# The output bias add and the beta add of each token tile on GpSimd, one slot ahead of VectorE

**Profiler page.** The page is one execution under the profiler, slowest core; times in us unless marked ns, Lnnn a source line. Parts: engine busy times, 40 slices in busy tenths (PEclk is TensorE's granted clock), DMA queues, the critical chain, the costliest instruction groups (busy, mean ns, idle before and its releaser), DMA issues.

```text
span 1603.6 us, 23316 instructions; the slowest of 8 cores (1599.6 to 1603.6 us)
## 1 busy us (share of the span) xinstructions
PE 1396.0 (87%) x6830; PEld 668.4 (42%) x6830; DVE 1282.5 (80%) x1638; ACT 1085.1 (68%) x1540; POOL 258.8 (16%) x577
## 2 busy tenths in 40 slices
PE   1897988888877765669999999989999999999987
PEld 0342343333333344434444444446744444444443
DVE  0342499988888889888998988978988988988951
ACT  0442278878888877757867867766867867877752
POOL 3000032223342332100100100100201100110021
PEclk9998899999999887889999999999999999999999
DMA  9986478755667644120111111110111120100111
GB/s 149 217 227 209 157 246 267 249 184 188 211 220 256 227 153 134 58 86 1 53 34 54 54 40 47 53 58 28 54 47 40 54 59 27 53 27 27 53 54 66
DMA packets 65838, 177.36 MB, mean 111 GB/s; under 512 B 4752, under 2 KB 29488, under 8 KB 61616
## 3 DMA queue, kind: packets, MB, share of 16 engines
q1 hardware_dynamic: 39984, 138.11, 26.5%
q0 software_dynamic: 4480, 12.58, 5.0%
q10 hardware_dynamic: 21248, 25.17, 4.4%
HBM read 146.47 MB, written 41.96 MB: 118 GB/s over the span
## 4 chain that ended last, share of the span: by engine, by line
PE 55%; DVE 19%; issue 11%; ACT 6%; DMA 4%; DVEq 3%; POOLq 1%; POOL 0%; ACTq 0%; SPq 0%
PE psy L622 23%; PE psc L597 22%; PE psc L710 2%; DVE hb L969 2%; DVE wt L919 2%; PE psy L721 2%; PE psy L696 2%; DVE xt L921 2%; PE psy L751 2%; DVE qc L930 2%; DVE hb L962 2%; DVEq L931 2%; DMA wks<-wk 2%; DVE wt L908 2%; DVE mxc L841 1%
## 5 line engine op out<-in xcount | busy, mean ns | idle before, releaser
L597 PE MATMUL psc<-xqF,tw 128*128 128x512 bf16 (+1 forms) x2560 | 485.9, 345 | 46.0 <-DVE ub L957 45.5
L622 PE MATMUL psy<-tw,hq 128*128 128x512 fp8e4 x2048 | 469.8, 382 | 0.8 <-ACT hq L1390 0.8
L597 PEld LDWEIGHTS psc<-xqF,tw 128*128 128x128 fp8e4 x2560 | 253.9, 100 | 266.4 <-issue 60.3
L622 PEld LDWEIGHTS psy<-tw,hq 128*128 128x128 f16 x2048 | 201.5, 98 | 240.0 <-issue 8.6
L710 PE MATMUL psc<-xT,GT 128*128 128x512 bf16 x1024 | 243.4, 394 | 57.2 <-ACT junk L1251 56.4
L1341 ACT ACTIVATE hb<-ub,cbcol,cws 128x512 f32<-128x512 f32 x256 | 197.2, 806 | 8.7 <-ACT ub L1319 0.7
L957 DVE TENSOR_TENSOR ub<-psc,f1bc 128x1024 f32<-128x1024 f32 (+1 forms) x160 | 161.5, 1009 | 49.8 <-PE psc L597 44.8
L1354 ACT ACTIVATE hb<-hb 128x1024 f32<-128x1024 f32 x120 | 126.6, 1055 | 102.1 <-DVE hb L969 101.4
L969 DVE SCALAR_TENSOR_TENSOR hb<-ub,cws,hb 128x512 f32<-128x512 f32 x256 | 182.8, 746 | 3.3
L962 DVE SCALAR_TENSOR_TENSOR hb<-ub,cws,hb 128x512 f32<-128x512 f32 x256 | 182.3, 744 | 0.0
L710 PEld LDWEIGHTS psc<-xT,GT 128*128 128x128 bf16 x1024 | 100.3, 101 | 189.3 <-issue 88.1
(11 more groups left out here) (122 smaller groups left out, 1339.3 us busy)
## 6 DMA issues: line engine op xcount, KB each, us to landing
sta<-w1T SPq DMA_DIRECT2D x24, 1024.0 KB, 7.3
sta<-w2T SPq DMA_DIRECT2D x24, 1024.0 KB, 8.4
xt<-x_tm SPq DMA_DIRECT2D x32, 512.0 KB, 6.8
x1s<-wt ACTq DMA_DIRECT2D x32, 512.0 KB, 3.1
rb<-x1s SPq DMA_DIRECT2D x32, 512.0 KB, 3.4
y<-rb SPq DMA_DIRECT2D x32, 512.0 KB, 2.8
xT<-x_fm POOLq DMA_DIRECT2D x16, 512.0 KB, 54.1
stb<-w1T SPq DMA_DIRECT2D x8, 1024.0 KB, 9.9
```

The source lines that it names most:

```text
L597: mm = t.matmul(psp[n % 2][:, a * 512:a * 512 + w], tw1[:, dc * H + c * 128:dc * H + c * 128 + 128], xqF[:, base:base + w], start=(dc == 0 ...
L622: return t.matmul(bank[:], hq[:, c * TT + sq * 128:c * TT + sq * 128 + 128], tw2[:, c * D + h * DH:c * D + (h + 1) * DH], start=False, sto ...
```

**Old kernel.**

- median of 3 runs: 1605.52 us (1604.44 to 1734.36)
- profiled execution: 1605.15 us, its span 1603.6 us
- spans of the 8 cores: 1599.6 to 1603.6 us
- busy: TensorE (PE): 1396.0 us, 87%
- busy: VectorE (DVE): 1282.5 us, 80%
- busy: ScalarE (ACT): 1085.1 us, 68%
- busy: GpSimd (POOL): 258.8 us, 16%
- chain that ended last: PE 55%, DVE 19%, issue 11%, ACT 6%, DMA 4%, DVEq 3%, POOLq 1%

**Task.**

```python
x: (16, 2048, 1024)  w_qkv: (3072, 1024)  w_fc: (1024, 1024)  w1: (4096, 1024)  w2: (1024, 4096)
qkv = einsum('bsd,ed->bse', x, w_qkv);  q, k, v = split(qkv, 3)
att = softmax(einsum('bqd,bkd->bqk', q, k) / sqrt(1024))
y = einsum('bqk,bvd->bqd', att, v)      # sums v over its own tokens: a factor per query times one row
y = einsum('bqd,ed->bqe', y, w_fc) + b_fc
h = x + y
a = (h - mean(h)) * rsqrt(var(h) + 1e-5) * gamma + beta
x1 = layernorm(x + a)
f = bit_linear(silu(depthwise_conv1d(bit_linear(x1, w1))), w2)
return layernorm(x1 + f)
```

**Patch.** GpSimd gets a new function, `add_rows(p)`: it adds the bias row to the token tile, into `wt`, and then the beta row to the token tile in place. It calls it for tile 0 ahead of its loop and for tile p + 1 between its two `layer_stats` of tile p. Both adds go from VectorE's program. The second residual there waits as before on the semaphore of the beta add, now GpSimd's, and on a new one for the gamma pass ahead of it.

```diff
@@ -281,6 +281,7 @@
     m_mm, mev_v, mev_a = sem("m_mm"), sem("mev_v"), sem("mev_a")
     g_mm, g_ev = sem("g_mm"), sem("g_ev")
     s_mm, negm_ev, exp_ev = sem("s_mm"), sem("negm_ev"), sem("exp_ev")
+    gm_ev = sem("gm_ev")
     wd_ev, we_ev, fac_ev = sem("wd_ev"), sem("we_ev"), sem("fac_ev")
     xs_v, xs_a = sem("xs_v"), sem("xs_a")
     v_mm, vrow_ev, vt_mm, vcol_ev = sem("v_mm"), sem("vrow_ev"), sem("vt_mm"), sem("vcol_ev")
@@ -544,8 +545,25 @@
                 g.tensor_tensor(out=L(p, o + 7), in0=L(p, o + 3), in1=L(p, o + 6),
                                 op=ALU.mult).then_inc(done_ev, 1)
 
+            def add_rows(p):
+                g.wait_ge(xt_ld[p % 2], 16 * (p // 2 + 1))
+                if p == 0:
+                    g.wait_ge(bc_ld, 48)
+                    g.wait_ge(yb_ev, 4)
+                if p >= 3:
+                    g.wait_ge(xq_ev, p - 2)
+                    g.wait_ge(x1_st[p % 3], 16 * (p // 3))
+                g.tensor_tensor(out=wtile(p), in0=xtile(p), in1=bfcBC[:], op=ALU.add
+                                ).then_inc(xb_ev, 1)
+                g.wait_ge(xb_ev, p + 1)
+                g.tensor_tensor(out=xtile(p), in0=xtile(p), in1=betaBC[:], op=ALU.add
+                                ).then_inc(hg_ev, 1)
+
+            add_rows(0)
             for p in range(NTK):
                 layer_stats(p, 0, h1_ev, sq1_ev, st1_ev)
+                if p + 1 < NTK:
+                    add_rows(p + 1)
                 layer_stats(p, 10, h2_ev, sq2_ev, st2_ev)
             for i in range(1, NTL + 1):
                 for sq in range(4):
@@ -902,11 +920,6 @@
                     v.wait_ge(bc_ld, 48)
                     v.wait_ge(yb_ev, 4)
                 v.wait_ge(xt_ld[p % 2], 16 * (p // 2 + 1))
-                if p >= 3:
-                    v.wait_ge(xq_ev, p - 2)
-                    v.wait_ge(x1_st[p % 3], 16 * (p // 3))
-                v.tensor_tensor(out=wtile(p), in0=xtile(p), in1=bfcBC[:], op=ALU.add
-                                ).then_inc(xb_ev, 1)
                 v.wait_ge(xb_ev, p + 1)
                 si = p // NQT
                 v.scalar_tensor_tensor(out=wtile(p), in0=yb[:, si * D:(si + 1) * D],
@@ -917,9 +930,9 @@
             def affine_residual(p):
                 v.wait_ge(st1_ev, p + 1)
                 v.scalar_tensor_tensor(out=wtile(p), in0=wtile(p), scalar=L(p, 3),
-                                       in1=gammaBC[:], op0=ALU.add, op1=ALU.mult)
-                v.tensor_tensor(out=xtile(p), in0=xtile(p), in1=betaBC[:], op=ALU.add
-                                ).then_inc(hg_ev, 1)
+                                       in1=gammaBC[:], op0=ALU.add, op1=ALU.mult
+                                       ).then_inc(gm_ev, 1)
+                v.wait_ge(gm_ev, p + 1)
                 v.wait_ge(hg_ev, p + 1)
                 v.scalar_tensor_tensor(out=wtile(p), in0=wtile(p), scalar=L(p, 6), in1=xtile(p),
                                        op0=ALU.mult, op1=ALU.add, accum_out=L(p, 10)
```

**Effect.** The kernel now needs 2.2% more time.

The change made the kernel slower: 1643.11 us median of 3 runs (1639.96 to 1643.4) against 1605.52 us, a ratio of 1.0224, with a 95% interval of 1.021 to 1.0239. The profiled execution spans 1638.4 us on its slowest core, against 1603.6 us. Now and then an execution of either kernel has the cores of one die slower at a lower granted clock (the 1734.36 us of the kernel before is one); the ratios here leave such runs out.

What follows compares the result with a forecast made beforehand. VectorE was taken to bound the 28 token-tile slots; 2.6 to 4.5 us of standing still against 2.44 saved, put at 1.25 us lost a slot, gave 35 us and 1640 us, range 1588 to 1670.

Steps and rivals of the forecast that it cites:

- VectorE bounds the slots: In the 28 token-tile slots VectorE is busy 47.82 of 50 us early on, TensorE and ScalarE about 42; slot 12.45 us.
- the two engines exclude each other: On SBUF passes: a long GpSimd add that starts first holds up VectorE's passes with two SBUF inputs.
- GpSimd's add comes first: In each slot add_rows follows the statistics, ready at 271.57, at once; VectorE's gamma pass comes at 271.94.
- The price of a GpSimd add: For 128x1024, between VectorE's 1.22 us and about 4 us; the middle, 2.6 us, was taken.
- VectorE's standing still: At gamma pass and second residual, one GpSimd add or nearly two: 2.6 to 4.5 us a slot, against 2.44 saved.
- The loss a slot: Standing still less the saved 2.44 us: 0.2 to 2.1 us lost, taken as 1.25 us over 28 slots, 35 us.
- nothing comes back outside the slots: The sum counted only the 28 token-tile slots, 35 us lost, with no gain elsewhere in the kernel.
- The other side: GpSimd's adds do not stop VectorE or fall beside its reductions: 36 us gained, 1569 us; faster by over 2% 0.15.
- hold a slot at 11.2 us: With 2.44 us off VectorE, TensorE and ScalarE would hold the slot at about 11.2 us, leaving some 1.3 us to gain.

**Why the prediction was right, and what it had wrong in size.**

The kernel became slower by 2.2% (1643.11 against 1605.52 us, forecast 1640) because GpSimd's two adds of 128x1024, put where they meet VectorE's gamma pass and second residual (the two passes of `affine_residual`), made each of them wait its turn. Those two passes grew from 1.28 to 3.36 and 3.13 us, 3.93 us together, in most slots, and by 3.38 us a slot on the mean of the 27 slots of core 0, while the two passes taken off VectorE were 2.44 us. The proof is the pair of runs on the kernel before: with two GpSimd adds per tile that no engine waits for it took 1736.26 us and two VectorE passes a slot grew in the same way, and with four GpSimd memsets at the same place none grew and the time did not move (ratio 1.0036, 0.9978 to 1.0093). With the bias add alone on GpSimd one pass a slot grew and the time was 1625.27 us, half of the loss.

The points in turn:

- That VectorE bounds the slots, so that what it gains or loses there shows: held. It is 13.44 us a slot before and 15.00 after, over 27 slots. The 12.45 us that the prediction called a slot is one of the short early ones.
- That the two engines exclude each other, inferred from one tiny GpSimd instruction that ended with VectorE's add (0.91 us instead of 0.19): held, both ways. Whoever starts first keeps its time (a gamma pass 0.21 us ahead kept 1.28 us and the GpSimd add stretched to 3.29). The Trainium skill, "SBUF - State Buffer", Who interferes with whom, says that the pair of ports these two share is locked for a whole instruction, and that a VectorE instruction with two SBUF inputs collides only with a GpSimd instruction that reads SBUF. The traces agree: 3.36 us against 1.28 beside an add, 1.27 beside a memset.
- That GpSimd's add comes first: held and stretched the gamma pass in 22 of the 27 slots of core 0, in 19 of them from 0.07 or 0.08 us ahead. In the other five the add came later or had been early enough, and the gamma pass kept its length.
- The price of a GpSimd add, for which no row stood: put at 2.6 us, measured at 2.35 where nothing held it up. The Trainium skill, "GPSIMD Engine Reference", Elementwise, has an add 1.96 times as long as VectorE's; 2.35 against 1.22 is 1.93 times here.
- VectorE's standing still: put at 2.6 to 4.5 us a slot. It is 3.93 us in a slot where both passes are met, and 3.38 us on the mean (the two passes took 69.1 us before and 160.4 after in the 27 slots). The 35 us of the forecast stand for 3.69.
- The loss a slot: put at 1.25 us and 28 slots, measured at 1.56 us in 27 slots, 42 us instead of 35. The mis-sized term is that one, and not by the two passes: with 3.38 us they alone give 0.94. The rest had been put at nothing. VectorE's other work took some 0.35 us a slot more; among it are scaling passes that GpSimd's adds met in its place, one of 3.28 us instead of 1.28. And VectorE was idle 0.26 us a slot more. In a short slot the new waits are plain: without the bias pass ahead of it the attention residual ends while ScalarE is still busy with the exponential and the quantization, so the first statistics (GpSimd's first `layer_stats` of the tile) gain little, and the gamma pass waits 0.56 us for them; a new semaphore between the gamma pass and the second residual adds 0.17 us. That slot adds up: 12.45 - 2.44 + 2.08 + 1.85 + 0.56 + 0.17 = 14.67 us, and the trace has 14.64, from 265.62 to 280.26. It lost 2.2 us; in the longer slots, in which VectorE had waits before, less is lost.
- That nothing comes back outside the slots: wrong, and it hid the error above. In the last four slots the GpSimd adds are mostly done before VectorE comes to its passes, only one of those eight is stretched (1.80 us), and they took 80.6 us instead of 85.4; the first tile is 3.6 us earlier. About 8 us of the 42 are returned there, which leaves 33.6. That the total came within 3 us of the forecast is in part luck: two errors of opposite sign.
- The other side, 36 us gained if GpSimd's adds stopped nobody: with both adds cut to one column and all waits kept the kernel took 1567.25 us (forecast for this case 1569), and its slots 12.09 us, 1.35 below before, where 1.3 had been put. The forecast let TensorE and ScalarE hold a slot at 11.2 us, but their busy times, 42.7 and 42.0 of 50 us, come to 10.6 and 10.5 us of a slot of 12.45, so that it held an allowance without a source. The total agrees in part by luck: the runs lie between 1556.53 and 1579.29 us, and in the profiled one, the fastest, the slots gave 36 us and the stretch around them another 10.

What the adds cost beyond the collision was seen when they were moved, the bias add behind VectorE's second residual and the beta add behind the second statistics: the gamma pass and the second residual were back at 1.28 us, and the kernel still took 1.0109 (1.0015 to 1.0202) times as long as before. Now a round of GpSimd's adds and statistics and VectorE's two passes, 13.16 us, set the slot; 1.07 us of it is a 128x1 GpSimd instruction that VectorE's attention residual held up. The change had two limits, then, and lifting the first uncovers the second.

One rival is settled by the trace of the changed kernel itself. TensorE's granted clock was lower with the change, 0.77 against 0.97 from 394 to 450 us, and its 16 matmuls of a half of the scores took 4.37 us instead of 3.62. But two slots of the same work, from one second residual to the next, last 14.64 and 14.63 us, the first at a granted clock of 1.00 (2.4 GHz throughout) and the second at 0.81. The windows of these slots (length; busy us of PE, PEld, DVE, ACT and POOL; clock, DMA share, GB/s):

```profile
265.62:280.26 14.64, 13.04 (x70) 6.09 (x69) 13.71 (x11) 11.51 (x18) 12.55 (x14) 1.00 0.86 263
324.34:338.97 14.63, 13.29 (x57) 5.66 (x56) 13.70 (x11) 9.94 (x17) 8.62 (x13) 0.81 0.31 94
```

VectorE is busy for 13.7 us in both, so in such a slot the clock costs nothing. In all, VectorE waited 3.6 us for TensorE from 240 to 640 us with the change and 1.6 us before; what the clock cost in the other slots was not measured apart.

**What to carry to other kernels.**

Work moved from VectorE to GpSimd is not free even on an idle GpSimd: look up which VectorE passes run at the moment when it will start, and count up to one whole GpSimd pass of standing still for each that has two SBUF inputs. Here an add of 1.22 us on VectorE became one of 2.35 us on GpSimd that stopped VectorE for 1.85 to 2.08 us. A GpSimd pass that only writes SBUF goes side by side with them (1.27 us beside a memset), and so does a GpSimd add with a VectorE reduction, which has one input (2.28 us beside an add, as alone). And even when the collision is taken away, add up the round of a slot through GpSimd, since statistics that were off the path come onto it behind two long adds.

**What the runs showed of the hardware.**

A blocked pass counts as busy. VectorE's busy time rose by 30.7 us while it did 64 instructions fewer, and GpSimd's 128x1024 adds show 2.35 us or 3.16 us by what they met. By the share of busy time alone VectorE would seem to have more work; the mean of one line against the same line before shows that it has not.

Tiny instructions are held up as well. In the kernel with the two adds moved behind the second residual and the second statistics a VectorE subtraction of 128x8 that takes 0.17 us elsewhere took 2.23 us beside the beta add, and a scaling pass with one input went from 1.28 to 2.37 us, so that one SBUF input is not a guarantee. Timeline of VectorE in that kernel, then of GpSimd:

```profile
509.04 2.23 DVE L905 TENSOR_TENSOR wgt<-wgt,mxc 128x8 f32<-128x8 f32 x1
...
522.57 2.37 DVE L880 TENSOR_SCALAR sta<-sta,wqcols 128x2048 f32<-128x2048 f32 x1
```

```profile
508.90 2.35 POOL L563 TENSOR_TENSOR xt<-xt,betaBC 128x1024 f32<-128x1024 f32 x1
...
521.51 2.34 POOL L563 TENSOR_TENSOR xt<-xt,betaBC 128x1024 f32<-128x1024 f32 x1
```

The scaling pass handles 2048 elements in 1.28 us, where a pass of 2048 that sums magnitudes takes 2.28; the Trainium skill, "SBUF - State Buffer", Who interferes with whom, counts such a double-speed mode of `tensor_scalar` among the passes that need the shared ports, and the 2.37 us agree.
